# Second expert layer of a two-layer model: slot rows and results by indirect transfers, batches 0 to 2 as one group, batch 3 alone, joined waits

## The chip, the cores and the metric

The kernel runs on one core of one Trainium2 chip. A core has five engines that run their own instruction streams and meet at semaphores: TensorE (PE, matmuls and transposes), VectorE (DVE), ScalarE (ACT), GpSimd (POOL) and SyncE (SP), and sixteen DMA engines that all queues share. The metric is the device time of the whole kernel in microseconds, as a median of runs.

## The reference

The input is 4 batches of 512 tokens with 128 channels, float32. Two layers follow one another, and each has an attention half and an expert half, both with an adaptive layer norm in front and a gated residual behind. Only the second layer's expert half is touched:

```
h = layernorm(x) * (1 + cb) + sb
probs = softmax(h @ Wr)                   # 8 experts
topk_probs, topk_experts = top_k(probs, 2)
e_flat = topk_experts.reshape(B, T*2)     # each token twice, in token order
pos  = how many earlier entries of the batch chose the same expert
keep = pos < 80                           # capacity of an expert for a batch
buf[e, b, pos] = h of the token           # kept entries only
y = relu(buf @ W1[e] + b1[e]) @ W2[e] + b2[e]      # 128 -> 512 -> 128
out[token] = sum over its two choices of keep * topk_prob * y[e, b, pos]
x = x + gb * out
```

So 4 x 512 x 2 entries go into 8 experts x 4 batches x 80 slots, and come back.

## The kernel before, in words

One list, `ORDER`, holds all stages by name, and every engine walks through it and runs its own part of each stage. So the order of the list is the order of each engine's queue: an engine that waits holds up everything that stands behind it in the list. `attention_stages` writes 16 steps a layer (4 batches x 4 groups of heads). Step s computes the transposed scores of step s (`scores_k`, PE, then ten exponentials on ACT), the scores of step s+3 for the row maxima (`scores_q`, PE, then reductions on DVE), the product of step s-1 with the values (`weigh`, PE), and `max_turn` for step s+2, in which POOL sends the maxima to DRAM and back into the operand tile by three small transfers and waits for the first in between. Other stages are spread between them as extras: the routing of a batch (norm, logits, softmax, top two, one-hot rows) runs one or two batches behind the attention, and for the second layer `position` counts on PE how many earlier tokens chose each expert.

The expert half of layer two is done by matmuls alone. `prepare(b)` runs on DVE: `split_gates` (four small operations) and `split_rows` (four on 128x512) cut gates and rows into three bfloat16 parts, and `fill_slots` builds one-hot matrices token -> slot, 128x640 four times. `dispatch(b, k)` multiplies rows and one-hot matrices (24 matmuls a batch, L820); `slots_turn` transposes the one-hot matrices on PE (L828) and copies them out on ACT (L507); `slot_weights` gathers the gates by matmul (L837). Then come the experts, one after another, with all four batches side by side, 320 columns: `expert_hidden` (four blocks, L847), `expert_out` (L854), `expert_turn` (transposes into `pvb`, L865; then five DVE operations that weigh the result and cut it into three parts), and `combine(e)` (48 matmuls, L879), which adds the weighed rows into the four batches' tokens in PSUM. Only four experts' weights fit (`W_SLOTS`): expert e+4 is loaded when e is done. `finish(b)` multiplies by the gate and adds to x, two DVE operations a batch, and SP stores the batch.

PE hands PSUM banks out in turn: `next_bank` waits, before it gives a bank, for the reader of its last use. `scores_k` takes two banks a couple. `weigh` waits for the exponentials that it reads, by `READY[j]`.

The order at the end of layer two: step 15 of the attention; `now` (the last `weigh`, `weigh_copy`, `normalise` of step 14, the routing of batch 2), mixed into `tail` (`normalise` of step 15, `out_turn`, `project`, norm, logits and routing of batch 3) the dispatch of batches 0 to 2; dispatch of batch 3; experts; `finish`.

## Time and profile before

| what | value |
|---|---|
| median of 3 runs | 691.83 us (691.79 to 697.78) |
| profiled execution, its own time | 694.0 us |
| its span, first to last instruction | 692.2 us |
| granted TensorE clock, mean | 0.902 of full speed |
| PE busy | 588.7 us, 85% |
| DVE busy | 450.1 us, 65% |
| ACT busy | 323.2 us, 47% |
| POOL busy | 97.7 us, 14% |
| chain that ended last, by engine | PE 58%, DVE 26%, ACT 6%, issue 6%, DMA 3%, POOL 1% |

Time is counted from the span's start. A busy share is an average over stages with different limits; the windows by stage and the chain of waits say which engine ends a stage. The chain is followed back from the last instruction: at each step to what released it, or to the instruction before it on its engine.

### The profile page before, as it was taken

To read this page: it belongs to the slowest core of one execution; us is meant where nothing else is said; L and a number is where in the kernel's file an instruction comes from. 1 tells how busy PE (TensorE), PEld (TensorE's weight loads), DVE (VectorE), ACT (ScalarE), POOL (GpSimd) and SP (SyncE) were. 2 spreads that over 40 slices of the span, in tenths; PEclk is the share of its full clock that TensorE was granted. 3 is DMA by queue.
4 is the path that set the end of the run, shared out by engine and by line. 5 is a ranking of instruction groups with operands and counts; after the bars stand their busy time and mean duration, and the time that the engine had idled before them with its cause. 6 is when DMAs were issued, how large, how long until landed. Compare 5 with 4: busy or idle time off the path is not lost.

```text
span 692.2 us, 15719 instructions
## 1 busy us (share of the span) xinstructions
PE 588.7 (85%) x6356; PEld 370.9 (54%) x6356; DVE 450.1 (65%) x1213; ACT 323.2 (47%) x594; POOL 97.7 (14%) x161
## 2 busy tenths in 40 slices
PE   4776989879987879999998968989898787899995
PEld 2444545445543437767675644545454343776884
DVE  4779797978894314544568497987869554552436
ACT  1211565735666613335432437675556651654430
POOL 5004232131121000000100122211111110000000
PEclk9655799989999869999999988999989997989999
DMA  7454622312000000002423152141100000001212
GB/s 204 119 170 121 175 66 82 86 44 66 28 5 5 1 0 1 1 1 68 122 67 106 36 141 78 52 122 49 51 4 5 5 1 1 1 2 32 62 31 62
DMA packets 43279, 39.34 MB, mean 57 GB/s; under 512 B 5692, under 2 KB 40892, under 8 KB 43196
## 3 DMA queue, kind: packets, MB, share of 16 engines
q1 hardware_dynamic: 40136, 37.54, 19.2%
q0 software_dynamic: 3072, 0.80, 0.6%
q8 instruction: 51, 0.84, 0.5%
q14 instruction: 20, 0.16, 0.1%
HBM read 24.03 MB, written 14.22 MB: 55 GB/s over the span
## 4 chain that ended last, share of the span: by engine, by line
PE 58%; DVE 26%; ACT 6%; issue 6%; DMA 3%; POOL 1%; SPq 0%; DVEq 0%; ACTq 0%
PE bank L799 9%; PE pvb L724 8%; PE pair L808 8%; PE bank L700 4%; DVE negmax L1066 3%; DVE negmax L1064 3%; PE pair L671 3%; PE bank L854 3%; DVE negmax L1060 3%; PE pair L879 2%; PE bank L820 2%; ACT pw L456 2%; PE bank L847 2%; DVE xn L980 2%; PE pair L750 2%
## 5 line engine op out<-in xcount | busy, mean ns | idle before, releaser
L456 ACT ACTIVATE pw<-bank 128x512 f32<-128x512 f32 x320 | 173.8, 597 | 110.5 <-PE bank L706 110.2
L724 PE MATMUL pvb<-pw,vaug 128*32 128x512 f32 (+3 forms) x1024 | 104.6, 488 | 7.6 <-ACT oT L478 7.2
L671 PE MATMUL pair<-kop,qop 55*128 55x384 bf16 (+3 forms) x512 | 74.7, 323 | 21.5 <-DVE negmax L1068 10.7
L700 PE MATMUL bank<-qop,kop 55*128 55x384 bf16 (+3 forms) x512 | 72.9, 316 | 22.6 <-ACT pw L456 21.7
L1064 DVE TENSOR_REDUCE negmax<-pair 128x2 f32<-128x1024 f32 x64 | 78.0, 1219 | 5.8 <-PE pair L677 4.5
L1215 DVE SCALAR_TENSOR_TENSOR xn<-pair,gate,xn 128x128 f32<-128x128 f32 x128 | 36.0, 344 | 65.0 <-PE pair L808 65.0
L494 ACT ACTIVATE pw<-bank,rest 128x512 f32<-128x512 f32 x64 | 43.6, 686 | 74.1 <-PE bank L799 74.0
L1066 DVE TENSOR_REDUCE negmax<-pair 128x2 f32<-128x768 f32 x64 | 61.0, 954 | 16.6 <-PE pair L677 16.4
L700 PEld LDWEIGHTS bank<-qop,kop 55*128 55x128 bf16 x512 | 27.6, 95 | 82.2 <-issue 43.6
L808 PEld LDWEIGHTS pair<-w,pw 128*128 128x128 f32 x512 | 62.3, 192 | 16.5 <-issue 14.2
L799 PE MATMUL bank<-hT,w 128*128 128x512 f32 x128 | 66.0, 642 | 0.0
L808 PE MATMUL pair<-w,pw 128*128 128x128 f32 x512 | 62.5, 275 | 0.7 <-DVE negmax L1068 0.7
L677 PEld LDWEIGHTS pair<-bits,wide 64*128 64x128 bf16 x1024 | 49.1, 101 | 15.2 <-issue 4.9
L706 PEld LDWEIGHTS bank<-bits,wide 64*128 64x128 bf16 x1024 | 48.3, 99 | 13.4 <-issue 2.8
L677 PE MATMUL pair<-bits,wide 64*128 64x64 bf16 x1024 | 53.4, 198 | 0.0
L706 PE MATMUL bank<-bits,wide 64*128 64x64 bf16 x1024 | 52.4, 195 | 0.0
L368 POOL DMA_DIRECT2D qop<-scr_m x64 | 33.3, 525 | 72.0 <-DMA scr_m<-mT 71.7
L363 POOL DMA_DIRECT2D scr_m<-mT x32 | 18.1, 567 | 177.9 <-ACT mT L466 177.9
L671 PEld LDWEIGHTS pair<-kop,qop 55*128 55x128 bf16 x512 | 26.9, 97 | 30.1 <-DVE negmax L1068 11.7
L1060 DVE TENSOR_REDUCE negmax<-pair 128x4 f32<-128x1024 f32 x32 | 39.0, 1219 | 2.8 <-PE pair L677 2.8
L799 PEld LDWEIGHTS bank<-hT,w 128*128 128x128 f32 x128 | 23.6, 202 | 20.2 <-issue 19.7
L724 PEld LDWEIGHTS pvb<-pw,vaug 128*32 128x32 f32 x1024 | 22.1, 113 | 21.9 <-ACT oT L478 9.5
(177 smaller groups left out, 852.2 us busy)
## 6 DMA issues: line engine op xcount, KB each, us to landing
qop<-scr_q SPq DMA_DIRECT2D x64, 102.0 KB
scr_q<-parts SPq DMA_DIRECT2D x48, 128.0 KB, 2.4
scr_k<-parts SPq DMA_DIRECT2D x48, 128.0 KB, 2.4
kop<-scr_k SPq DMA_DIRECT2D x64, 96.0 KB
w<-in_L_ffn_W SPq DMA_DIRECT2D x16, 256.0 KB, 3.3
x<-in_L_attn_x SPq DMA_DIRECT2D x4, 256.0 KB, 7.6
qop<-scr_m POOLq DMA_DIRECT2D x64, 6.0 KB, 2.1
w<-in_L_ffn_W SPq DMA_DIRECT2D x1, 1024.0 KB, 9.8
```

Of the source, the lines that this page charges most:

```text
L456: nc.scalar.activation(pw[:, (s % 2) * ST_UNITS + 2 * k + v,:], src[:], ACT.Exp, scale=SCALE)\
L494: nc.scalar.activation(pw[:, (n % 3) * FC[0] + f,:], src[:], ACT.Relu, bias=b1[0][:, e, f:f + 1]).then_inc(hidden0, 1)
L671: mm(u[:, v, c0:c0 + n], qop[rows, b % 2, 2 * g + pr, i * P:(i + 1) * P], kop[rows, b % 2, 2 * g + pr, 0:n], start=True, stop=False)
L677: last = mm(u[:, v, at:at + HALF], halves(v, half), mask_q[rows, rows], start=False, stop=(half == 1))
L700: mm(dst[v][:, c0:c0 + n], kop[rows, b % 2, 2 * g + pr, j * P:(j + 1) * P], qop[rows, b % 2, 2 * g + pr, j * P:T], start=True, stop=False)
L706: last = mm(dst[v][:, at:at + HALF], halves(v, half), mask_k[rows, rows], start=False, stop=(half == 1))
L724: last = mm(pvb[32 * h:32 * h + 32, j * P:T], vaug[:, b * NI + j, col:col + 32], pw[:, (s % 2) * ST_UNITS + slot, c0:c0 + T - j * P], star ...
L799: mm(dst[:], w1_0[:, e, f * P:(f + 1) * P], hT[:, b * T:(b + 1) * T], start=True, stop=True).then_inc(bank_full, 1)
L808: last = mm(u[:, 0, i * C:(i + 1) * C], pw[:, (n % 3) * FC[0] + f, i * P:(i + 1) * P], w2_0[:, e, f,:], start=(f == 0), stop=(f == FC[0] - 1))
L1060: V.tensor_reduce(nm[:,:,:, 1], u[:].rearrange("p r (j n) -> p r j n", j=2), AX, ALU.max, negate=True).then_inc(reduced, 1)
L1064: V.tensor_reduce(nm[:,:, pr, 3], u[:], AX, ALU.max, negate=True).then_inc(reduced, 1)
L1066: V.tensor_reduce(nm[:,:, pr, 2], u[:,:, 0:384], AX, ALU.max, negate=True)\
```

## The change

Rows go to slots and results to tokens by indirect transfers, which POOL issues: each partition's row goes to a row of a DRAM table whose number stands in a small tile. `routed` takes the place of `xn`: 132 columns, of which the last four hold twice the token's number, its two weights and its first expert. Two DRAM tables are filled by SP at the start of layer one: `slot_rows` (2560 rows x 528 B) with 8192, `token_rows` (4096 rows x 512 B) with zero; a row number past the table is dropped.

`position(b)` on DVE now works out `slot_at` (eight small operations; `away` and the gate products fall away). `scatter(b)` on POOL, right behind it in the list, issues eight indirect transfers of 128 rows (four tiles, two choices). SP waits for them and loads the batch's slots back as `fetched` (80 partitions x 8 x 528 B). `dispatch(b, k)` is now four transposes, and `slot_weights(b)` six small DVE operations on `fetched`. `expert_home(g, e)` on POOL issues one indirect transfer of 80 rows for each batch of the group, from one of four buffers (`Y_BUFFERS`). At the end SP loads `token_rows` back, 512 KB a batch, and `finish(b)` adds a token's two rows and then x. `prepare`, `slots_turn`, `combine` and the cutting into three parts are gone. The experts run twice: over batches 0 to 2 (240 columns), then over batch 3 (80 columns). All eight experts' weights are resident; those of 4 to 7 are loaded after the attention, into slots of `pw`.

The joined waits: `next_couple` waits once where both banks have the same semaphore, and `weigh` waits once a step, for all ten exponentials, ahead of j = 0.

```diff
+GROUPS = ((0, 1, 2), (3,))
+Y_BUFFERS = 4
...
@@ SP, layer one, behind the loads of its expert weights
+                    sp.wait_ge(blanks, 2)
+                    sp.dma_start(slot_rows.rearrange("(r p) c -> p r c", p=P),
+                                 blank[:, 0,:].unsqueeze(1).to_broadcast([P, SLOTS // P, ROW])).then_inc(blank_slots, 16)
+                    sp.dma_start(token_rows.rearrange("(r p) c -> p r c", p=P),
+                                 blank[:, 1, 0:C].unsqueeze(1).to_broadcast([P, 2 * NT, C])).then_inc(blank_tokens, 16)
                 write_parts(L, 2)
...
-            for e in range(W_SLOTS, NE):
-                load_expert(e)
+            for b in range(B):
+                if b == B - 1:
+                    sp.wait_ge(pv_done, LAYERS * STEPS)
+                    for e in range(W_SLOTS, NE):
+                        load_expert(e)
+                sp.wait_ge(scattered[b], 16 * 2 * NI)
+                if b:
+                    sp.wait_ge(buf_ready, 2 * b)
+                    sp.wait_ge(slot_w_ready, b)
+                sp.dma_start(fetched[:], slot_rows.rearrange("(e b n) c -> b n e c", e=NE, b=B)[b]).then_inc(row_in, 16)
+            for n in range(len(GROUPS) * NE - Y_BUFFERS, len(GROUPS) * NE):
+                sp.wait_ge(homed[n % Y_BUFFERS], homes(n))
+            for b in range(B):
+                sp.dma_start(back[:, b].rearrange("p i k c -> p i (k c)"),
+                             token_rows.rearrange("(b i p k) c -> b p i (k c)", b=B, i=NI, k=2)[b]).then_inc(back_in[b], 16)
...
@@ POOL
+            def scatter(b):
...
+                pool.wait_ge(rows_ready, b + 1)
+                for t in range(b * NI, (b + 1) * NI):
+                    for k in range(2):
+                        pool.indirect_dma_start(out=slot_rows, out_offset=bass.IndirectOffsetOnAxis(slot_at[:, k, t:t + 1], 0),
+                                                in_=routed[:, t,:], in_offset=None, bounds_check=SLOTS - 1,
+                                                oob_is_err=False).then_inc(scattered[b], 16)
+            def expert_home(g, e):
...
+                pool.wait_ge(y_ready, 2 * (n + 1))
+                for nth, b in enumerate(GROUPS[g]):
+                    pool.indirect_dma_start(out=token_rows, out_offset=bass.IndirectOffsetOnAxis(home[:, b, e:e + 1], 0),
+                                            in_=y_rows[n % Y_BUFFERS][:, nth * C:(nth + 1) * C], in_offset=None,
+                                            bounds_check=2 * B * T - 1, oob_is_err=False).then_inc(homed[n % Y_BUFFERS], 16)
...
@@ PE
-                dst = [next_bank(weights, first + v + 1) for v in range(2)]
+                dst = next_couple((weights, first + 1), (weights, first + 2))
...
                     if gs >= 1:
                         pe.wait_ge(pv_copied, gs)
-                pe.wait_ge(weights, ST_UNITS * gs + READY[j])
+                    pe.wait_ge(weights, ST_UNITS * (gs + 1))
...
             def dispatch(b, k):
                 dst = next_bank(buf_ready, 2 * b + k + 1)
+                if k == 0:
+                    pe.wait_ge(row_in, 16 * (b + 1))
+                for j in range(4):
+                    last = nc.tensor.transpose(dst[:, j * CAPACITY:(j + 1) * CAPACITY], fetched[:, 4 * k + j, 0:C],
+                                               ident[0:CAPACITY, 0:CAPACITY])
...
@@ DVE
+            def expert_turn(g, e):
...
+                if n >= Y_BUFFERS:
+                    v.wait_ge(homed[n % Y_BUFFERS], homes(n - Y_BUFFERS))
+                V.tensor_tensor(y, pvb[0:CAPACITY, 0:nb * C].rearrange("p (b c) -> p b c", b=nb),
+                                slot_w[:, e, bs].unsqueeze(2).to_broadcast([CAPACITY, nb, C]), ALU.mult).then_inc(y_ready, 1)
+                v.wait_ge(y_ready, 2 * n + 1)
+                V.tensor_tensor(y, y, gates[0:CAPACITY, B:2 * B, 1,:][:, bs], ALU.mult).then_inc(y_ready, 1)
...
             def finish(b):
+                v.wait_ge(back_in[b], 16)
+                V.tensor_tensor(upd[:], back[:, b,:, 0,:], back[:, b,:, 1,:], ALU.add).then_inc(summed, 1)
+                V.tensor_tensor(xb, xb, upd[:], ALU.add).then_inc(x_done, 1)
...
@@ order of the stages
+    return out + ([("gate_turn", b), ("acc_start", b)] if L == 0 else [("position", b), ("scatter", b)])
...
+    def dispatch(b):
+        return [("dispatch", b, 0), ("dispatch", b, 1), ("slot_weights", b)]
+    out += attention_stages(1, {0: later[3][:6], 1: later[3][6:11], 2: later[3][11:], 10: dispatch(0), 14: dispatch(1)})
...
+    every = [(g, e) for g in range(len(GROUPS)) for e in range(NE)]
+    experts = [[("expert_hidden", *every[0])]]
+    for n in range(len(every) + 1):
+        experts.append(([("expert_hidden", *every[n + 1])] if n + 1 < len(every) and every[n + 1] != (1, 0) else []) +
+                       ([("expert_out", *every[n])] if n < len(every) else []) +
+                       ([("expert_turn", *every[n - 1]), ("expert_home", *every[n - 1])] if n else []))
+    out += now + tail[:-2] + dispatch(2) + experts[0] + experts[1] + tail[-2:]
+    out += sum(experts[2:NE + 1], []) + dispatch(3) + [("expert_hidden", 1, 0)] + sum(experts[NE + 1:], [])
```

`tail[-2:]` is `position` and `scatter` of batch 3; `now` ends with those of batch 2.

## Rows read from the trace of the kernel before

**Rows 1.** Windows: length, busy PE, PEld, DVE, ACT, POOL, granted clock, DMA share, GB/s.

```profile
582.00:603.00 21.00, 19.57 (x178) 15.12 (x177) 7.62 (x29) 9.30 (x13) 1.26 (x2) 0.87 0.01 2
603.00:623.00 20.00, 17.44 (x225) 13.71 (x223) 11.93 (x43) 10.87 (x15) 0.00 (x0) 0.83 0.01 2
623.00:684.00 61.00, 58.85 (x521) 46.98 (x521) 23.94 (x42) 21.77 (x41) 0.00 (x0) 1.00 0.13 36
```

**Rows 2.** Chain that ended last, from 581 us: start, length in us, engine, tile, line.

```profile
581.77 3.26 PE bank L820 x12
...
585.88 2.51 PE bank L820 x12
588.42 0.62 ACT pw L500
...
620.18 3.64 ACT qop L507 x4
...
665.46 2.68 PE pair L879 x48
668.14 0.44 PE pvb L865 x4
668.58 2.15 PE bank L854 x8
670.74 2.15 PE bank L847 x8
...
688.80 0.69 DVE x L1108
```

**Rows 3.** Timeline: batch 2's positions, batch 3's norm and logits; start, length.

```profile
581.80 0.19 DVE L1201 TENSOR_TENSOR pos<-pair,away 128x32 f32<-128x32 f32 x1
...
595.76 0.23 POOL L348 TENSOR_SCALAR ve<-mv 128x4 f32<-128x4 f32 x1 [32.54 <-DVE mv L972]
...
601.35 1.03 PE L762 MATMUL pair<-rest,hT 128*128 128x8 f32 x8 [1.02 <-ACT hT L410]
```

**Rows 4.** POOL's own transfers: duration ns min/median/max by line; issue to landing.

```profile
L363 POOL DMA_DIRECT2D scr_m<-mT x32: 530/536/759, 55.3 to 548.5; - x32
DMA to landing us min/median/max: 1.6/1.7/6.0
...
L368 POOL DMA_DIRECT2D qop<-scr_m x64: 508/525/557, 57.9 to 551.0; - x64
DMA to landing us min/median/max: 1.8/2.1/5.9
```

**Rows 5.** Chain: sixteen weight loads and matmuls of 128 columns, float32, at full clock.

```profile
400.83 2.07 PE pair L808 x16
```

**Rows 6.** SP's loads of 256 KB, us to landing; windows with DMA share, GB/s last.

```profile
w<-in_L_ffn_W SPq DMA_DIRECT2D x16, 256.0 KB, 3.3
...
75.00:80.00 5.00, 4.82 (x32) 1.81 (x30) 3.92 (x8) 1.15 (x3) 0.56 (x1) 0.61 1.00 256
80.00:85.00 5.00, 4.51 (x84) 2.39 (x86) 4.86 (x11) 4.28 (x8) 1.04 (x2) 1.00 0.36 98
```

**Rows 7.** Timeline: POOL arithmetic beside a DVE operation with two SBUF inputs.

```profile
560.79 3.00 DVE L1265 TENSOR_TENSOR slots<-rest,pos 128x640 bf16<-128x640 f32 x4
...
560.98 0.70 POOL L348 TENSOR_SCALAR ve<-mv 128x4 f32<-128x4 f32 x1 [9.49 <-DVE mv L972]
...
561.75 1.47 POOL L350 TENSOR_TENSOR rstd<-ve,negh 128x4 f32<-128x4 f32 x1
```

**Rows 8.** Timeline: PE, POOL and SP where the attention meets the change.

```profile
105.95 0.26 SPq L289 DMA_DIRECT2D qop<-scr_q  x1
...
521.31 1.07 PE L724 MATMUL pvb<-pw,vaug 128*32 128x512 f32 x8 [0.15 <-ACT oT L478]
...
541.52 0.21 PE L787 MATMUL pair<-sel,bits 128*128 128x8 bf16 x2 [1.98 <-DVE negmax L1068]
...
548.51 0.53 POOL L363 DMA_DIRECT2D scr_m<-mT  x1 [6.62 <-ACT mT L466]
```

More of the change, by code:

```diff
@@ L58 @@
 WHERE = {(2 * pr + v, j): (2 * k + v, c0) for k, jobs in enumerate(COUPLES) for pr, j, c0 in jobs for v in range(2)}
-READY = [max(WHERE[h, j][0] for h in range(GH)) + 1 for j in range(NI)]
 PACKS = dict(
@@ L382, in split_part @@
                         .then_inc(split[n], 1)
-            work = dict(far_rows=far_rows, clear=clear, stat=stat, lat=lat, max_turn=max_turn, split_part=split_part)
+            work = dict(far_rows=far_rows, clear=clear, stat=stat, lat=lat, max_turn=max_turn, split_part=split_part,
+                        scatter=scatter, expert_home=expert_home)
             for name, *at in ORDER:
@@ L818, in dispatch @@
-                for i in range(NI):
-                    for part in range(3):
-                        last = mm(dst[:, 0:4 * CAPACITY], rows[:, part, i,:], slots[b % 2][:, i, 4 * k:4 * k + 4,:],
-                                  start=(i + part == 0), stop=(i == NI - 1 and part == 2))
-                last.then_inc(bank_full, 1)
-            def slots_turn(b, i):
-                dst = next_bank(slotsT_ready, NI * b + i + 1)
-                tb = dst[0:CAPACITY,:].bitcast(BF16)
-                for e in range(NE):
-                    last = nc.tensor.transpose(tb[:, e * P:(e + 1) * P], slots[b % 2][:, i, e,:], identb[:])
-                last.then_inc(bank_full, 1)
@@ L869, in combine @@
[L869 to L884 removed]
+                    pe.wait_ge(y_ready, 2 * n - 1)
@@ L886, in _ @@
+                pe.wait_ge(yT_ready, n + 1)
+                for nth in range(len(GROUPS[g])):
+                    last = nc.tensor.transpose(pvb[0:CAPACITY, nth * C:(nth + 1) * C],
+                                               oT4[:, e % 2, nth * CAPACITY:(nth + 1) * CAPACITY], ident[:])
+                last.then_inc(y_turned, 1)
             work = dict(modulation=modulation, gate_factors=gate_factors, low_rank=low_rank, turn=turn, lat=lat,
```

311 lines of the change are left out of this document (135 added, 176 removed).

## The prediction

> **What bounds the kernel now.** I read the windows by stage first, then the chain that ended last, then the timelines of the last 110 us, and last the transfers that POOL issues itself. The windows show that the stretch which the change rewrites is PE's: from 623 to 684 us PE is busy 58.9 of 61 us at full clock, while DVE and ACT have a third of that and POOL nothing [rows 1]. Between 582 and 623 PE has 37.0 of 41 us at 0.83 to 0.87 of the clock [rows 1]. The chain says what PE does there: an expert costs a period of 2.68 (combine) + 0.44 (turn) + 2.15 (out) + 2.15 (hidden) = 7.42 us, eight times, and ahead of the experts stand dispatch blocks of 3.26 and 2.51 and slot copies of 3.64 us [rows 2]. The last DVE operation ends at 689.5, the span at 692.2: 2.7 us for the last store [rows 2].
>
> **Removed.** Combine, 8 x 2.68 = 21.4 us of PE on the chain. The dispatch matmuls, slot transposes and copies ahead of the experts fall away, and so does `prepare` on DVE.
>
> **Added: 64 indirect transfers on POOL**, 32 of 128 rows (`scatter`) and 32 of 80 (`expert_home`). None is in the trace. The nearest rows are POOL's own plain transfers: 525 ns with 24 pieces of 256 B (L368), 536 with 48 (L363), by the shapes of the tiles [rows 4]. From below, POOL's cost hardly grows with the pieces: 0.54 us. From above, it grows in proportion to them: 0.536 x 128/48 = 1.43 and 0.536 x 80/48 = 0.89. A row that is looked up costs more than a plain piece, so I lean to the upper half: 1.1 us for a scatter, 0.8 for a home. A transfer lands 1.7 to 2.1 us after issue [rows 4]; I take 2.
>
> **The chain at the end of the attention, step by step.** Batch 2's positions are read until 582.0 [rows 3]. Without `prepare`, 6 us of DVE in step 14, I put that 1 us earlier (between 6 earlier and 3 later: `position` and `slot_weights` add DVE work in steps 8 to 14). `position(2)` adds seven small operations at about 0.2 each, the price of the old one [rows 3]: 582.0 - 1.0 + 1.4 = 582.4. Eight scatters: 582.4 + 8.8 = 591.2. Landed 593.2. SP's fetch of 338 KB: 256 KB took 3.3 [rows 6], so 3.5: **596.7**.
>
> Beside it batch 3 goes to its logits, which end at 602.4 now [rows 3]. Off that path come the block of 3.26 ahead of `normalise` and about 1.6 of the 2.51 ahead of `out_turn` [rows 2], and some 1.6 more of slot transposes and copies ahead of `turn`: 6.5. On it come `position(2)` ahead of `normalise` on DVE, 1.3 of it uncovered, and POOL: `stat(3)`, at 595.8 now [rows 3], stands behind the eight scatters and waits about 0.8 for them. 602.4 - 6.5 + 1.3 + 0.8 - 1.0 = **597.0**. So fetch and logits end together. `dispatch(2)` is eight transposes at 0.44 for four [rows 2], 0.9, and an ACT copy of 0.62 [rows 2]: experts start at **598.5**; now the last slot copies, 3.64 us from 620.2, still run beside the first expert's first block [rows 2].
>
> **The experts.** Group 0 has 240 of 320 columns: three quarters of 2.15 + 2.15 + 0.44 = 3.55, times 8 = 28.4. Group 1 has 80 columns. A quarter would be 1.2 us an expert; but each matmul still loads 128 columns of weights, and sixteen float32 loads with matmuls of 128 columns take 2.07 [rows 5], so from above 2.07 + 0.11 = 2.2. I take 2.2: 17.4 in all (lower end 9.5). `position(3)` and `dispatch(3)` with its copy cut in with 0.5 + 1.5. PE ends at 598.5 + 28.4 + 2.0 + 17.4 = **646.3**. Behind it stand an ACT copy, two DVE products, the last home and its landing: 0.6 + 0.5 + 0.6 + 2.0 = 3.7: 650.0.
>
> Does POOL keep up? `position(3)` follows two hiddens and one out, 598.5 + 4.8; its DVE part ends near 605.3; `scatter(3)` near 614.1. Homes of expert 0 have been ready since 602 to 608, but stand behind it. Then 24 x 0.8 = 19.2 brings POOL to 633.3, about when PE turns the last expert of the group. The fifth turn, near 620, needs the first buffer, landed at 614.1 + 2.4 + 1.2 = 617.7: covered by 2 us. `dispatch(3)` needs its fetch at 614.1 + 2 + 3.5 = 619.6 and is reached near 627: covered by 8.
>
> **The way back.** SP loads 4 x 512 KB. The first: 3.3 for 256 KB and 1.0 for as much again at 256 GB/s [rows 6]; three more at 2.0: 10.4. The last `finish` is two operations of 0.69 [rows 2], 1.4, then the same 2.7 for the store. 650.0 + 10.4 + 1.4 + 2.7 + 0.5 for semaphores = **665**. The load back is new on the path and stands in place of nothing.
>
> **What I cost at nothing, and its cover.** (1) The joined waits. `weigh` at j = 0 already waits for ACT's copy of `pvb` [rows 8], and that copy stands behind the last exponentials of the same step in ACT's queue; so waiting for all ten adds nothing. As a gain: PE's idle time there is ended by that copy; at most its 0.15 us [rows 8] in 32 steps, 5 us. I take 0. (2) The blanks: 1.35 + 2.10 MB at 256 GB/s are 13.4 us of all DMA engines, on SP's queue behind layer one's weights, which are through by about 82 [rows 6]: done by 96, ahead of batch 2's operand loads at 105.95 [rows 8], by 10 us. Without that cover up to 13. (3) `scatter(0)` and `(1)` in POOL's queue: `max_turn` stands behind them. The tighter case: positions of batch 1 at 541.5 on PE [rows 8], rows ready near 545, scatters until 553.8, so `max_turn(15)`, at 548.5 now [rows 8], comes 5 us late; its scores are one and a half steps of about 10 us away, of which its two trips take 5. Covered. `dispatch(1)` needs its fetch at 553.8 + 5.5 = 559.3, and PE gets there near 560: no cover. At 1.43 a scatter it is 2.6 late, on PE and, through `slot_weights`, on DVE.
>
> **A rule against the change.** A 128x4 product on POOL took 1.47 us and an addition 0.70 while DVE ran `fill_slots` [rows 7]; the addition took 0.23 elsewhere [rows 3]. So DVE can hold POOL up, by about 0.45 an instruction. The Trainium skill, SBUF — State Buffer, "Who interferes with whom", says that some DVE operations share a port pair with GpSimd and that the descriptors of a GpSimd DMA can't be written meanwhile; the rows agree for POOL's arithmetic, and no transfer of POOL's shows it here (minima and medians lie within 20 ns of each other, the longest is 759 ns) [rows 4]. By the rows' medians the sum stays 665; by that rule it is the second rival's.
>
> **Rivals.** *POOL becomes the bound.* An indirect transfer costs more than in proportion, since each row's number is read and checked against a bound. Let each cost T. `scatter(2)` ends at 582.4 + 8T; from there to the rows of batch 3 are 14.1 (591.2 to 605.3 above); then 8 scatters, 32 homes, a landing of 2.0 and the way back, 10.4 + 1.4 + 2.7 + 0.5: in all 613.5 + 48T. That meets 692.2 at T = 1.64, three times the plain transfer; at T = 2.0 it gives 710. For it: 64 transfers on one engine, nothing measured. Against: from 24 to 48 pieces the plain one grew by 11 ns [rows 4]. Chance 0.23.
> *DVE holds the transfers up* by 0.45 each: 1.55 and 1.25. 582.4 + 14.1 + 16 x 1.55 + 32 x 1.25 + 17.0 = 678. Against: in group 0 DVE runs only two operations an expert. Chance 0.12.
> *The blanks lose their cover* and cost the whole 13: 678. For it: the DMA engines were busy all the time from 75 to 80 [rows 6], and `max_turn`'s trips then take up to 6 us [rows 4]. Chance 0.05.
>
> **How the numbers follow.** Forecast: a span of 665. The profiled execution took 694.0 with a span of 692.2, and the median of the runs is 691.8, so the median lies 0.4 under the span: 665 again, within rounding. Chance 0.57; its own range 655 to 677 (group 1 at the lower price -8; fetch, attention and scatters at the upper price +3 to +12). Better than 655: 0.03. What a measurement tells from no change is about 1%, 7 us: faster means under 685. Faster: 0.57 + 0.12 + 0.05 + 0.03 = 0.77, less 0.01 for several at once. Of the first rival's 0.23, T between 1.5 and 1.8 is "same", 0.05; slower 0.19. The range 655 to 700 holds the forecast, the two middle rivals and a third of the first: 0.57 + 0.17 + 0.07 = 0.81.
>
> **What would show it.** Indirect transfers on POOL of 0.5 to 1.4 us; experts starting near 598; 3.5 us an expert in group 0 and 2.2 in group 1; no PE wait for `homed` through DVE; 10 us from the last landing to the last load. Wrong if POOL is busy without a gap from 583 to the end (first rival), if POOL's transfers lengthen beside DVE (second), or if the first layer's step 5 starts late (third).

## The result: 10 us faster, less than half of the gain that was forecast

| what | before | changed kernel |
|---|---|---|
| median, runs side by side | 691.81 us | 681.33 us (680.53 to 681.85) |
| ratio, 95% interval | | 0.9858 (0.9811 to 0.9905) |
| the same comparison on a second chip | 689.73 us | 677.07 us, 0.9851 (0.9801 to 0.9902) |
| span of the profiled execution | 692.2 us | 678.9 us |
| granted TensorE clock, mean | 0.902 | 0.868 |
| PE, DVE, POOL busy | 588.7, 450.1, 97.7 us | 559.5, 421.4, 158.8 us |

The forecast was 665, with a range of 655 to 700. The direction and the range held; 16 of the 27 us of gain didn't come. Single executions of one kernel lie more than 1% apart here, and those of a slower state are left out of the ratios, so small differences are read below as distances within one execution.

The windows of the changed kernel, with the stretches of [rows 1] as far as they still exist:

```profile
582.00:603.00 21.00, 11.63 (x54) 8.86 (x54) 6.33 (x30) 1.60 (x4) 9.22 (x10) 0.57 0.32 87
603.00:623.00 20.00, 19.11 (x96) 16.48 (x95) 6.50 (x37) 11.48 (x27) 7.13 (x8) 0.85 0.20 61
623.00:665.00 42.00, 34.07 (x214) 30.42 (x212) 11.89 (x34) 19.71 (x58) 30.59 (x33) 0.86 0.15 37
665.00:679.00 14.00, 0.00 (x0) 0.00 (x0) 5.53 (x8) 0.00 (x0) 0.00 (x0) 0.50 0.72 228
```

In [rows 1] PE had hardly a gap after 623. Now it idles 8 of 42 us there, while POOL, which had nothing to do, is busy for 30.6; and from 582 to 603 PE is busy for 11.6 us instead of 19.6, at a clock of 0.57 instead of 0.87.

The chain that ended last (start, length, engine, tile, line) answers to [rows 2]:

```profile
593.13 0.97 POOL slot_rows L394
594.41 0.97 POOL slot_rows L394
595.76 1.05 POOL rstd L416
596.91 1.12 DVE routed L1029 x4
598.17 1.10 PE bank L672 x4
600.22 1.85 PE pair L838 x8
602.06 1.16 PE bank L899 x8
604.12 5.89 PE bank L911 x16
...
634.24 2.41 DMA token_rows<-rot,home
641.78 2.60 DMA token_rows<-full,home
652.72 2.17 DMA token_rows<-rot,home
...
663.89 2.16 DMA token_rows<-rot,home
666.13 3.99 DMA kop<-token_rows
```

Where PE's blocks of 2.68, 0.44 and 2.15 us stood, the chain now runs from landing to landing of POOL's transfers. It enters through POOL as well: batch 3's norm (`rstd`) stands right behind `scatter(2)`.

The price of POOL's transfers, by groups (count, busy us, mean ns, then idle time ahead of them and what ended it), from 560 us on; this answers to [rows 4]:

```profile
L394 POOL DMA_INDIRECT slot_rows<-routed,slot_at x16 | 16.0, 1003 | 43.8 <-DVE slot_at L1271 39.5 <-issue 4.3
L406 POOL DMA_INDIRECT token_rows<-rot,home x16 | 15.0, 940 | 5.5 <-issue 4.3 <-DVE rot L1316 1.2
L406 POOL DMA_INDIRECT token_rows<-full,home x16 | 14.6, 912 | 5.7 <-issue 4.3 <-DVE full L1316 1.4
```

A scatter took 1.00 us, a home 0.91 to 0.94, and between any two stands a further 0.30 us in which POOL waits for nothing that the profile shows (4.3 us of "issue" over 14 gaps). So the pitch is 1.28 and 1.22 us; forecast were 1.1 and 0.8. The waits from 613 to 665 (who <- for whom, total, times, longest) show who pays:

```profile
DVE full L1313 <- DMA token_rows<-full,home: 9.1, 4, 3.3
DVE rot L1313 <- DMA token_rows<-rot,home: 8.3, 3, 3.1
POOL token_rows L406 <- issue: 8.5, 28, 0.3
PE pvb L931 <- DVE rot L1313: 2.9, 3, 1.4
```

DVE waits 17.4 us until a home has left its buffer (`homed`), and PE waits for DVE. POOL itself waits for hardly anything but its own 0.30 us: from 613.74 to 659.70 it works without a break, and its last home ends at 664.80.

**The balance** by the profiled execution, against the forecast 665: `scatter(2)` starts at 585.3 instead of 582.4 (+2.9); from there to the start of the last home 78.6 us (to 663.89) instead of 65.6 (650.0 less 2.0 for the landing is 648.0; less 582.4; +13.0); from there to the end of the span 15.0 instead of 17.0 (-2.0). Together +13.9, and 678.9 it is. The 13.0 in the middle are what the experiments were made for.

### The profile page after: what moved, and what is told of

Read it like the earlier page. It is cut to its first block, busy times and chain, and to the rows that moved or that the text cites. A ratio compares the mean times of both kernels' runs of the same rounds, so it can differ in the third digit from the quotient of the medians.

```text
span 678.9 us, 14663 instructions
## 1 busy us (share of the span) xinstructions
PE 559.5 (82%) x5781; PEld 350.5 (52%) x5781; DVE 421.4 (62%) x1187; ACT 315.7 (47%) x618; POOL 158.8 (23%) x227
## 4 chain that ended last, share of the span: by engine, by line
PE 51%; DVE 19%; issue 8%; POOL 4%; ACT 4%; DMA 2%; POOLq 0%; DVEq 0%; ACTq 0%; SPq 0%
PE pvb L800 9%; PE bank L875 8%; PE pair L884 8%; PE bank L776 5%; DVE negmax L1115 3%; PE pair L747 3%; DVE negmax L1113 3%; ACT pw L523 2%; DVE negmax L1109 2%; PE pair L810 2%; POOL token_rows L406 2%; PE bank L782 2%; POOL slot_rows L394 2%; PE pair L838 1%; PE pair L826 1%
## 5 line engine op out<-in xcount | busy, mean ns | idle before, releaser
L800 PE MATMUL pvb<-pw,vaug 128*32 128x512 f32 (+3 forms) x1024 | 106.1, 494 | 7.6 <-ACT oT L545 7.2
L747 PE MATMUL pair<-kop,qop 55*128 55x384 bf16 (+3 forms) x512 | 75.4, 326 | 19.6 <-DVE negmax L1117 10.2
L776 PE MATMUL bank<-qop,kop 55*128 55x384 bf16 (+3 forms) x512 | 74.5, 323 | 20.6 <-ACT pw L523 19.5
L1285 DVE SCALAR_TENSOR_TENSOR routed<-pair,gate,routed 128x128 f32<-128x128 f32 x128 | 36.0, 344 | 61.8 <-PE pair L884 61.8
L1115 DVE TENSOR_REDUCE negmax<-pair 128x2 f32<-128x768 f32 x64 | 61.0, 954 | 18.4 <-PE pair L753 18.3
L875 PE MATMUL bank<-hT,w 128*128 128x512 f32 x128 | 62.7, 615 | 0.0
L434 POOL DMA_DIRECT2D qop<-scr_m x64 | 33.4, 527 | 71.9 <-DMA scr_m<-mT 71.9
L394 POOL DMA_INDIRECT slot_rows<-routed,slot_at x32 | 32.0, 1000 | 52.2 <-DVE slot_at L1271 43.6
L414 POOL TENSOR_SCALAR ve<-mv 128x4 f32<-128x4 f32 x16 | 3.6, 227 | 152.8 <-DVE mv L1021 152.7
## 6 DMA issues: line engine op xcount, KB each, us to landing
token_rows<-blank SPq DMA_DIRECT2D x1, 2048.0 KB, 14.4
```

Source lines behind the costliest of these rows:

```text
L394: pool.indirect_dma_start(out=slot_rows, out_offset=bass.IndirectOffsetOnAxis(slot_at[:, k, t:t + 1], 0), in_=routed[:, t,:], in_offset=No ...
L747: mm(u[:, v, c0:c0 + n], qop[rows, b % 2, 2 * g + pr, i * P:(i + 1) * P], kop[rows, b % 2, 2 * g + pr, 0:n], start=True, stop=False)
L776: mm(dst[v][:, c0:c0 + n], kop[rows, b % 2, 2 * g + pr, j * P:(j + 1) * P], qop[rows, b % 2, 2 * g + pr, j * P:T], start=True, stop=False)
L800: last = mm(pvb[32 * h:32 * h + 32, j * P:T], vaug[:, b * NI + j, col:col + 32], pw[:, (s % 2) * ST_UNITS + slot, c0:c0 + T - j * P], star ...
L875: mm(dst[:], w1_0[:, e, f * P:(f + 1) * P], hT[:, b * T:(b + 1) * T], start=True, stop=True).then_inc(bank_full, 1)
L1115: V.tensor_reduce(nm[:,:, pr, 2], u[:,:, 0:384], AX, ALU.max, negate=True)\
```

## The experiments

### Is POOL the bound at the end?

*Homes of batches 1 and 2 left out.*

```diff
-                for nth, b in enumerate(GROUPS[g]):
+                for nth, b in enumerate(GROUPS[g][:1]):
```

> The changed kernel without the homes of batches 1 and 2 (16 of 32 transfers; the results of those two batches are left out of the sum), all else as it was. Theory (POOL sets the end): POOL loses 16 x 1.22 = 19.5 us and falls behind PE; the end is then PE's: first expert block at 604.1, group 1 from 636.9 on in steps of 2.05, last home near 656, kernel near 672. Rival (PE or DVE sets the end): no change, 680 to 682.

Measured: 674.4 us, 0.9805 (0.9757 to 0.9853); span 672.0. Up to 636 us its trace lies within 0.1 us of the changed kernel's; then the last home ends at 657.8 instead of 664.8, and no wait of DVE for a home is left in the list of waits:

```profile
656.91 0.91 POOL L406 DMA_INDIRECT token_rows<-rot,home  x1 [0.30 <-issue]
```

So POOL's queue, with all that hangs on it, costs **7.0 us** between these two executions; the ratios lie 0.5% apart, 3 to 4 us, which is no more than their intervals. Some 5.5 of the 7.0 are POOL's own work, which has no break until 659.70; 1.5 are two gaps at the end, in which POOL waits for results while PE stands at half clock (below). The other 6 of the 13.0 aren't POOL's queue behind `scatter(3)`. In the run without the homes they lie at these places: 2.7 ahead of the first expert block (18.8 us behind the start of `scatter(2)` instead of 16.1), 2.4 from there to group 1 (32.8 instead of 30.4, the first two blocks at half clock), 0.8 from there to the last home.

*The same rows in fewer transfers.* Group 0's 240 slots of an expert are consecutive rows of the table, so they can go home as 2 x 120 rows instead of 3 x 80:

```diff
+FULL = 120
+PARTS = ((0, 1), (3,))
...
-                for nth in range(len(GROUPS[g])):
-                    last = nc.tensor.transpose(pvb[0:CAPACITY, nth * C:(nth + 1) * C],
-                                               oT4[:, e % 2, nth * CAPACITY:(nth + 1) * CAPACITY], ident[:])
+                rows = (FULL, CAPACITY)[g]
+                for nth in range(len(PARTS[g])):
+                    last = nc.tensor.transpose(pvb[0:rows, nth * C:(nth + 1) * C],
+                                               oT4[:, e % 2, nth * rows:(nth + 1) * rows], ident[:])
...
```

The part that is left out fetches numbers, weights and gates in the new layout.

> The changed kernel with the 240 slots of an expert in group 0 sent home as two transfers of 120 rows instead of three of 80 (24 homes instead of 32, the same rows; the numbers and weights are fetched by two more loads, and DVE works them out once for the group). Theory (a transfer has a price of its own, about 0.9 us and 0.30 between two, and hardly depends on its rows): a home of 120 rows takes 0.95 to 1.0, POOL loses about 9 us and falls behind PE, last home near 657 instead of 664.8, kernel 673 to 675. Rival (the price goes with the rows): 1.36 us each, POOL ends as late as before, 680 to 682.

> Homes of 120 rows alone, once more beside the others on the same chip. If POOL's queue at the end is what set the changed kernel's time: again 8 to 12 us below the changed kernel (677.1 on this chip, 681.3 on the first), 667 to 670. If the first four executions were only executions at a high clock: 672 or more.

Measured: 669.64, 0.971 (0.964 to 0.978), and again 671.77, 0.9741 (0.9693 to 0.9788): the first below the 673 to 675 that were expected, the second 1.8 above the 667 to 670. The groups of the second (from 560 us):

```profile
L424 POOL DMA_INDIRECT token_rows<-full,home x12 | 11.7, 976 | 5.3 <-issue 2.7 <-DVE full L1349 1.1 <-DVE rot L1346 1.1
L424 POOL DMA_INDIRECT token_rows<-rot,home x12 | 11.6, 970 | 4.4 <-issue 3.4 <-DVE rot L1349 1.1
```

The mean over 120- and 80-row transfers is 0.97 us: half as many rows again cost 0.09 us more (1.00 in the timeline against 0.91). Nearly all of the price belongs to the transfer and not to its rows. From the start of `scatter(2)` to the end of the last home it is 71.9 us in both profiled executions, about as in the run that left half of the homes out (72.5), and 79.5 in the changed kernel. A small part isn't POOL's: with two transposes and shorter products an expert of group 0 takes 3.47 us instead of 3.58, and group 1 starts 0.6 earlier behind the first block.

### Why did the experts start late, and `scatter(3)` with them?

The timeline of the changed kernel (the engine's idle time ahead stands in brackets):

```profile
596.91 1.11 DVE L1029 TENSOR_SCALAR routed<-x,mv,rstd 128x128 f32<-128x128 f32 x4 [1.55 <-POOL rstd L416]
...
604.12 5.89 PE L911 MATMUL bank<-bufT,w 128*128 128x240 f32 x16 [0.89 <-issue]
...
605.30 0.19 DVE L1228 TENSOR_TENSOR sel<-oh 128x32 bf16<-128x32 f32 x1
...
611.47 0.19 PE L863 MATMUL pair<-sel,bits 128*128 128x8 bf16 x2
...
613.74 1.10 POOL L394 DMA_INDIRECT slot_rows<-routed,slot_at  x1 [16.94 <-DVE slot_at L1271]
```

Batch 3's choice is there at 605.5, but PE counts positions only at 611.47, behind two expert blocks at half clock and one out block; POOL idles 16.9 us meanwhile.

*The order alone.*

```diff
-    out += now + tail[:-2] + dispatch(2) + experts[0] + experts[1] + tail[-2:]
+    two = dispatch(2)
+    out += now + tail[:-2] + two[:2] + tail[-2:] + two[2:] + experts[0] + experts[1]
```

> The changed kernel with one move in the list of stages: position and scatter of batch 3 stand ahead of the first expert's blocks instead of behind two of them. Theory (POOL sets the end: from scatter(3) on, its 40 transfers follow one another without a gap, at 1.28 and 1.22 us each): scatter(3) starts near 607.9 instead of 613.7, although the first expert block starts about 2 us later, the last home ends near 659 instead of 664.8, and the kernel takes about 675.5 instead of 681.3. Rival (PE sets the end, POOL is only busy beside it): the expert blocks start 2 us later, so 681 to 683.

Measured: 687.68, 0.9959 (0.9924 to 0.9995): a miss. In the profiled execution `scatter(3)` starts 22.7 us behind `scatter(2)` instead of 28.5, the 5.8 us that were expected. But that execution (692.31) is the slowest of its ten, and there PE ran group 1 at 0.50 of the clock, busy without a gap, 3.55 us an expert instead of 2.05 (window):

```profile
650.00:665.00 15.00, 15.00 (x74) 15.00 (x74) 3.20 (x10) 7.18 (x22) 8.21 (x9) 0.50 0.10 26
```

The last home ended 83.9 us behind the start of `scatter(2)` instead of 79.5. The mean clock of all ten lies at 0.851 to 0.868, and that of the changed kernel's executions at 0.866 to 0.883, so the same can have taken the gain from the others; no trace of them shows it.

*The clock alone.* PE gets 39 matmuls that nothing reads, into its gaps:

```diff
+            def warm(n):
+                pe.wait_ge(pv_copied, LAYERS * STEPS)
+                for _ in range(n):
+                    mm(pvb[:], identb[:], packs["bits"][:, 0:512], start=True, stop=True)
...
+    now.insert(-2, ("warm", 10))
+    busy = {"normalise": 3, "out_turn": 3, "project": 20, "turn": 3}
+    tail = sum([[t] + ([("warm", busy[t[0]])] if t[0] in busy else []) for t in tail], [])
```

> The changed kernel with 39 added bfloat16 matmuls of 128x512 into the idle value bank between 580 and 600 us, in the gaps in which PE waits for batch 2's choice, for batch 3's transposed results, its norm and its row turn; nothing reads them. Theory (PE's clock stood at half between 584 and 610 because PE had been idle ahead and in between, and this delays batch 3's rows): granted clock near 1.0 in 584 to 610, the projection 3.4 instead of 5.8 us, logits 1.0 instead of 1.85, the first two expert blocks 3.2 instead of 5.9; scatter(3) starts 5 to 7 us earlier, and the kernel takes 674 to 676. Rival (the clock falls whatever PE does there): the added matmuls run at half clock too, and the kernel takes 681 to 686.

Measured: 680.15, 0.9869 (0.9823 to 0.9914): no gain over the changed kernel. The clock came only in part: 1.00 from 580 to 597, but 0.53 from there to 603, and the first two expert blocks took 6.12 us, where 3.2 were expected. Batch 3's norm had its statistics 2.9 us earlier (7.2 instead of 10.1 behind the start of `scatter(2)`). Then (timeline, with the changed kernel's line 596.91 above to compare):

```profile
590.72 0.37 DVE L1026 BATCH_NORM_AGGREGATE mv<-stats 128x2 f32<-128x6 f32 x4
...
594.34 1.04 POOL L416 TENSOR_TENSOR rstd<-ve,negh 128x4 f32<-128x4 f32 x1
...
595.49 1.11 DVE L1034 TENSOR_SCALAR routed<-x,mv,rstd 128x128 f32<-128x128 f32 x4 [4.40 <-POOL rstd L416]
```

DVE's wait for POOL grew from 1.55 to 4.40 us: `rstd` stands behind the eight transfers of `scatter(2)`. PE at half clock and POOL's queue ended within 0.1 us of one another, and each hid the other. What half clock costs in the first expert blocks no run shows by taking it away: in all of them these blocks took 5.0 to 6.4 us.

*All three: the added matmuls, `rstd` behind the fifth of `scatter(2)`'s transfers, and `position(3)` and `scatter(3)` ahead of `dispatch(2)`.* The lines of the added matmuls stand above and are left out here.

```diff
+    now[-1] = ("scatter", 2, slice(0, 5))
+    tail.insert([t[0] for t in tail].index("stat") + 1, ("scatter", 2, slice(5, 8)))
...
-    out += now + tail[:-2] + dispatch(2) + experts[0] + experts[1] + tail[-2:]
+    out += now + tail + dispatch(2) + experts[0] + experts[1]
```

> The changed kernel with POOL's 64 transfers as they were, but the second stretch of them earlier: added matmuls, batch 3's rstd behind the fifth transfer of scatter(2), position and scatter of batch 3 ahead of dispatch(2). Theory (POOL sets the end from scatter(3) on, and batch 3's rows were late for two reasons at once, PE at half clock and the rstd behind scatter(2); either alone hid the other): scatter(3) starts at 599 to 602 instead of 613.7, homes begin with the first result near 613 and need 32 x 1.22 = 39 us, last home near 653 to 656, kernel 669 to 673. Rival (added matmuls alone gave 0 to 1 us at scatter(3); the other two add nothing because the experts still start at 603): 678 to 681.

> Homes of 120 rows, and with them the edits that bring batch 3's rows and the experts forward (added matmuls, rstd behind the fifth transfer of scatter(2), position and scatter of batch 3 ahead of dispatch(2)); the way back as in the changed kernel. Theory (with POOL out of the way, PE's late and half-clocked start is the next bound): scatter(2) to the last home 73 instead of the 72 to 74 of homes of 120 rows alone only if the experts still start at the fetch of batch 2; otherwise 3 to 5 us less than that run, 665 to 667 beside its 669.6. Rival (the experts start when batch 2's fetch lands, 19 us behind the start of scatter(2), in both): within 1.5 us of the run with homes of 120 rows alone.

Measured: with POOL's 32 homes 677.91, 0.982 (0.9767 to 0.9874), where 669 to 673 were expected; with homes of 120 rows 669.81, 0.9726 (0.9679 to 0.9773), against 671.77 for these alone. In both, `scatter(3)` starts 18.6 us behind `scatter(2)` instead of 28.5: POOL was ready ten us earlier, and the time hardly moved. For the homes of 120 rows the rival named the reason. From the start of `scatter(2)` to the first expert block it takes 19.8 us with the edits, 19.0 with packed homes alone, 18.8 in the changed kernel. With the edits these are eight transfers with `rstd` between them (12.5), landing and SP's turn (1.2), the fetch (4.1, for which `dispatch(2)` waits now), the dispatch and its copy (2.0). So there is a third chain, the fetch of batch 2, and the last home ends 72.0 us behind the start of `scatter(2)` with the edits and 71.9 without: in the changed kernel the same 4.1 behind its issue at 596.55 end at 600.6, and the logits let `dispatch(2)` start at 601.9. The late start is the price of eight scatters and a fetch, and nothing that was moved shortened it. With 32 homes there is more: in the profiled execution (687.24, the slowest of four) PE ran group 1 at 0.50 again, 3.55 us an expert, and the last home ended 82.9 us behind the start of `scatter(2)`. The other three executions have no trace.

### The second attention

In the changed kernel `max_turn(15)` left POOL at 551.14, directly behind `scatter(1)`, 15.1 us after `max_turn(14)` (11.0 before), and batch 2's positions were read 1.6 us later than before.

```diff
-    return out + ([("gate_turn", b), ("acc_start", b)] if L == 0 else [("position", b), ("scatter", b)])
+    return out + ([("gate_turn", b), ("acc_start", b)] if L == 0 else [("position", b)] + ([("scatter", b)] if b != 1 else []))
...
-    out += attention_stages(1, {0: later[3][:6], 1: later[3][6:11], 2: later[3][11:], 10: dispatch(0), 14: dispatch(1)})
+    out += attention_stages(1, {0: later[3][:6], 1: later[3][6:11], 2: later[3][11:], 10: dispatch(0), 13: [("scatter", 1)]})
...
+    now[-2:-2] = dispatch(1)
```

> The changed kernel with scatter(1) behind max_turn(15) in POOL's queue (it stood ahead of it) and dispatch(1) after the last attention step, where PE waits for batch 2's choice anyway, instead of in step 14. Theory (the second attention was 2.5 us ahead of the kernel before at step 10 and 3.6 behind at step 15, because scatter(1) held up max_turn(15) by 2.6 us and dispatch(1) took 1.6 us of PE): steps 14 and 15 come 3 to 5 us earlier, positions of batch 2 are read near 579 to 580 instead of 583.5, and the kernel takes 676 to 678. Rival (the loss is the granted clock, 0.50 to 0.78 from 550 to 570, which falls whatever stands in POOL's queue): positions of batch 2 stay at 583 and the kernel at 680 to 682.

> The edit of scatter(1) behind max_turn(15) and dispatch(1) after step 15 once more, in more rounds: its four executions lay between 675 and 687, so it isn't settled. Theory (the profiled execution was right: max_turn(15) at 543.6 instead of 551.1): 3 to 6 us below the changed kernel beside it. Rival (what the attention gains comes back as half clock in the expert stage, 0.50 from 636 to 650): within 2 us of it.

Measured: 680.89, 0.9886 (0.9805 to 0.9967), and again 681.36, 0.9861 (0.9806 to 0.9915), beside 0.9851 for the changed kernel on that chip. `max_turn(15)` did come earlier (8.8 us after `max_turn(14)` in both), and the time didn't move. That fits a delay that was covered, as the prediction had it, but the two profiled executions don't prove it: `scatter(2)` starts at 576.6 in the first and at 587.1 in the second. Executions of the very same kernel differ too. First the one above (span 678.9), then the one on the second chip (span 675.6), by the start of `scatter(1)` and the windows from 550 to 570:

```profile
541.06 1.09 POOL L394 DMA_INDIRECT slot_rows<-routed,slot_at  x1 [2.02 <-DVE slot_at L1271]
550.00:560.00 10.00, 9.62 (x62) 5.12 (x66) 1.64 (x4) 3.01 (x7) 2.60 (x4) 0.72 0.18 42
560.00:570.00 10.00, 9.28 (x82) 3.68 (x83) 3.25 (x19) 6.79 (x13) 1.29 (x2) 0.50 0.01 2
...
538.90 1.08 POOL L394 DMA_INDIRECT slot_rows<-routed,slot_at  x1 [2.02 <-DVE slot_at L1271]
550.00:560.00 10.00, 9.53 (x98) 5.75 (x96) 3.78 (x18) 4.80 (x9) 2.20 (x4) 0.92 0.17 36
560.00:570.00 10.00, 8.68 (x97) 4.16 (x96) 1.93 (x8) 6.53 (x13) 0.14 (x1) 0.83 0.01 2
```

PE is about equally busy, but at 0.72 and 0.50 of the clock in the one and 0.92 and 0.83 in the other; `scatter(2)` starts at 585.3 and 581.8. Of these 3.5 us, 2.2 are there at `scatter(1)` already; up to it PE is busy 18.4 us at 0.91 from 460 to 480 in the one and 17.9 at 1.00 in the other. So the +2.9 of the balance is no fixed cost of the change: it comes and goes between executions, along with the granted clock; two traces don't show more.

> The changed kernel once more, as the measure for the kernels beside it: single executions of it and of the kernel before have lain up to 1% apart. If its time follows the mean granted clock of an execution (25 executions of the kernel before: 685 at 0.916 to 692 at 0.902, about 3.6 us for 0.01), executions of it lie between 678 and 685 with the slower ones at the lower clock; otherwise no order by clock is seen.

Measured: 677.07; its executions lie at 675.4 to 677.6 with clocks of 0.877 to 0.883, and at 682.4 and 682.8 with 0.878 and 0.866. The order by clock is weak within this kernel; over 25 executions of the kernel before it is clearer (684.9 at 0.916, 690.5 to 691.8 at 0.901 to 0.907).

The profile of the first run of the moved scatter shows the same thing at the other end (windows):

```profile
604.00:620.00 16.00, 16.00 (x86) 13.95 (x85) 4.55 (x9) 9.93 (x24) 11.67 (x12) 1.00 0.20 51
620.00:632.00 12.00, 11.01 (x71) 9.94 (x71) 4.26 (x12) 6.42 (x17) 8.95 (x11) 0.95 0.11 30
632.00:650.00 18.00, 18.00 (x88) 17.98 (x87) 3.40 (x10) 8.19 (x25) 13.21 (x15) 0.50 0.12 31
```

This execution (span 673.4) reached the experts 8.7 us earlier than the first one of the changed kernel, and then PE ran nearly all of group 1 at 0.50 of the clock, busy without a gap: 3.55 us an expert (639.52, 643.06, 646.61 for the starts of three hidden blocks) instead of 2.05. It is no single case. In all eight profiled executions with 32 homes PE falls to half clock within group 1, before its work is done; in none of the seven with 24 or 16 homes does it. The changed kernel's last stretch, and then the homes of 120 rows:

```profile
655.00:665.00 10.00, 6.26 (x28) 5.61 (x28) 2.87 (x10) 1.96 (x6) 6.36 (x7) 0.50 0.10 28
...
636.00:655.00 19.00, 16.43 (x134) 15.50 (x133) 5.46 (x18) 11.43 (x40) 12.42 (x14) 1.00 0.13 34
```

In five of the eight (the changed kernel, twice, among them) DVE waited for homes and PE had gaps ahead of the fall; in the other three it had hardly any. What decides it wasn't tried. It is a rival that stays open for the edits that brought `scatter(3)` or the attention forward without taking homes away: what they gained can have gone into half clock.

### The way back

*Batches 0 to 2 are loaded back as soon as group 0's homes have landed*, with 32 homes, and with homes of 120 rows:

```diff
-            for n in range(len(GROUPS) * NE - Y_BUFFERS, len(GROUPS) * NE):
-                sp.wait_ge(homed[n % Y_BUFFERS], homes(n))
-            for b in range(B):
+            for g, bs in enumerate(GROUPS):
+                for n in range((g + 1) * NE - Y_BUFFERS, (g + 1) * NE):
+                    sp.wait_ge(homed[n % Y_BUFFERS], homes(n))
+                for b in bs:
                     sp.dma_start(back[:, b].rearrange("p i k c -> p i (k c)"),
...
```

> The changed kernel with one edit in SP's queue: the results of batches 0 to 2 are loaded back and stored as soon as the homes of group 0 have landed, and only batch 3 waits for those of group 1. Theory (behind the last home stand one landing, four loads and four finishes of 1.5 us, of which three can run beside the homes of group 1): last store 4 to 5 us earlier, kernel 676 to 678. Rival (the loads back run beside the homes and slow POOL's transfers or their landing down by as much): 680 to 682.

> Homes of 120 rows and batches 0 to 2 loaded back as soon as group 0's homes have landed, their finishes behind the last expert. Theory (early loads brought nothing with 32 homes because each home's landing, for which DVE and so the next result wait, grew beside the loads, 3.8 us instead of 2 to 3; with POOL ahead no result waits for a landing): 3.5 to 4.5 us below the run with homes of 120 rows alone, 664 to 666. Rival (the loads hold up the last homes as before): within 1.5 us of it.

Measured: 679.66, 0.987 (0.9782 to 0.9958), no gain over the changed kernel that stands out of the spread; with packed homes 668.15, 0.9691 (0.9638 to 0.9744), 3.6 us below these alone. In both the last home is followed by some 10 us instead of 14. But with 32 homes the last home itself ended 1.9 us later, counted from the start of `scatter(2)`: 1.2 because DVE waited longer for homes to land beside the loads (the longest landing took 6.1 us instead of 3.9), and 0.7 because POOL's last two transfers started while DVE ran `finish`, and took 1.35 and 1.21:

```profile
DVE full L1314 <- DMA token_rows<-full,home: 12.6, 5, 3.8
...
664.50 1.35 POOL L407 DMA_INDIRECT token_rows<-rot,home  x1 [1.06 <-DVE rot L1317]
```

The wait was 9.1 us, longest 3.3, in the changed kernel. With packed homes one short wait for a landing is left:

```profile
DVE rot L1347 <- DMA token_rows<-rot,home: 1.0, 1, 1.0
```

The traces account for the 3.6: the end behind the last home is 4.5 us shorter than with packed homes alone, and the last home 1.0 later. The two intervals overlap, so the ratios alone wouldn't show it.

### The joined waits alone, on the kernel before

```diff
-                dst = [next_bank(weights, first + v + 1) for v in range(2)]
+                dst = next_couple((weights, first + 1), (weights, first + 2))
...
-                pe.wait_ge(weights, ST_UNITS * gs + READY[j])
+                    pe.wait_ge(weights, ST_UNITS * (gs + 1))
```

> The kernel before with the joined waits alone: two banks of a couple waited for at once, and one wait a step for all ten exponentials. The prediction: no effect, since PE waits for the copy of the value bank anyway, 691.8 (gain of at most 5). Rival (the 2.5 us by which the changed kernel is ahead at step 8 of the second attention come from the joined waits): 689 to 690. Other rival: the first products of a step wait for the last exponentials and lose time: 693 or more.

Measured: 689.92 against 689.71, 1.0003 (0.9978 to 1.0028). No effect.

### All edits together

> The changed kernel with five edits: homes of 120 rows; batches 0 to 2 finished early; the added matmuls of the clock run; batch 3's rstd on POOL behind the fifth of scatter(2)'s eight transfers instead of behind all of them; position and scatter of batch 3 ahead of dispatch(2). Theory (POOL's queue sets the end twice: its rstd behind scatter(2), and its last 40 transfers): rstd of batch 3 near 592.5 instead of 596.8, scatter(3) starts near 600 to 603 instead of 613.7 and is done before the first results, PE sets the end of the experts near 650, the way back shrinks from 14 to about 9, kernel 658 to 664. Rival (what is taken off POOL comes back as half clock on PE between 597 and 660, as in the run with position moved alone): 668 to 674.

> All edits together: scatter(1) behind max_turn(15) and dispatch(1) late; added matmuls; batch 3's rstd behind the fifth transfer of scatter(2); position and scatter of batch 3 ahead of dispatch(2); homes of 120 rows; batches 0 to 2 loaded back early, their finishes behind the last expert on DVE, where it waits for batch 3's load anyway. Theory: 3 to 7 us below the 665.6 of the kernel without the first edit, 659 to 663. Rival (the granted clock takes it back): 664 to 667.

The first has packed homes, early loads back, the added matmuls, `rstd` behind the fifth transfer and `position(3)` first: 665.59, 0.9649 (0.9582 to 0.9716), between the 658 to 664 that were expected and the rival's 668 to 674. The second adds the edits of the attention and puts the three early finishes behind the last expert: **664.14, 0.9627 (0.9579 to 0.9676)**, within its rival's range. It is the fastest of all, 26 us under the kernel before and 13 under the changed kernel by the medians of that chip (677.07), 15 by the ratios. Most of this is packed homes (7.6 to 9.7, the two ratios 0.9741 and 0.971 against 0.9851, of 689) and early loads back (3.6). What the other edits add, 2 to 4 us by the ratios, is within the intervals.

## Why the prediction was wrong, step by step

**Two steps failed, and the larger** is "Does POOL keep up?": "24 x 0.8 = 19.2 brings POOL to 633.3". The 24 homes of group 0 took from 624.3 to 653.6, 29.3 us, and the buffers' cover of 2 us was gone. The mechanism is the first rival's, at a price that it held to be harmless: it gave 613.5 + 48T and named T = 1.64, where it meets the kernel before. The point that mattered was where it overtakes the forecast, 613.5 + 48T = 665, that is T = 1.07. The forecast's own prices make a mean of (16 x 1.1 + 32 x 0.8) / 48 = 0.9; measured were (16 x 1.28 + 32 x 1.22) / 48 = 1.24. A margin of 0.17 us a transfer stood against bounds of 0.54 to 1.43. By the rival's formula 1.24 gives 673. The rest to 678.9 is `scatter(2)`'s later end (3.1), the longer way from there to `scatter(3)` (18.4 instead of 14.1) and 1.5 of gaps at the end, less 2.9 behind the last home, within rounding.

The other step is the start of the experts, which were to run at full clock from 598.5 on. Without POOL's queue the kernel would still have taken 672.0, 7 above the forecast (the run without 16 homes): `scatter(2)` 2.9 later, the first block 2.7 and the first two blocks 2.4 beyond the sum, 0.8 in group 1, less 2.0 at the end, within rounding. So the range held by luck in part: errors of 7.0 and 7 added up and stayed inside it.

**The price.** The scatter lay within its bounds, the home did not (upper bound 0.89, with the gap 1.22). "It grows in proportion to them" was the wrong shape: 80, 120 and 128 rows cost 0.91, 1.00 and 0.97 to 1.00. And the 0.30 us between two transfers stood in no bound: the plain transfers of [rows 4] follow one another without it (two of L368 in 1.04 us).

**Experts at 598.5**: 604.1, 5.6 late. Of this 2.9 are the execution's own lag at `scatter(2)`. The rest came over the logits, which ended at 602.1 (the fetch was there at 600.6): the eight scatters (10.1 instead of 8.8) held `rstd` up, the logits took 1.85 us at half clock instead of 1.03, and `dispatch(2)` with its copies 2.1 instead of 1.5. The half clock was not in the sum at all: from 584 to 604 PE had gaps and got 0.50 to 0.59, where it had 0.71 to 1.00 before; the first two blocks took 5.89 us instead of some 3.2 (two of the later ones take 3.6).

**`scatter(3)` at 605.3**: 613.7. The prediction put it "two hiddens and one out" behind the experts' start, 4.8 us; at half clock these took 7.4.

**Experts' prices**: right. 3.58 us an expert in group 0 where PE wasn't held up (forecast 3.55), 2.05 in group 1 at full clock (forecast 2.2), where a quarter of the columns would have been 1.2; that fits the weight loads of [rows 5], which were busy 13.5 of 16 us there (640 to 656, in the run without 16 homes). At half clock it was 3.55, a price that the forecast didn't have.

**Way back**: 15.0 instead of 17.0, from the start of the last home. The loads went faster than 256 GB/s (some 350 in the window); after the first (3.99 us to land) each finish of 1.5 us ended after its load.

**At no cost**: joined waits, right (1.0003). Blanks, right: they landed in 14.4 and 15.5 us, the second `max_turn` behind their issue sent its maxima back 4.5 us later than before (95.9 against 91.4), and the fourth stands at 115.5 in both. `scatter(1)` ahead of `max_turn(15)`: 4 us of delay there, and none in the time when it was taken away; whether cover or half clock hid it stays open. `dispatch(1)` "no cover": PE showed no wait for its rows.

**The second rival** (DVE holds POOL up) is real, but small. Timeline of the run with all edits but the attention's: the home of 1.26 us started while `finish` ran, whose two inputs lie in SBUF; the last home had no such company:

```profile
646.70 0.69 DVE L1362 TENSOR_TENSOR x<-x,upd 128x512 f32<-128x512 f32 x1
646.91 1.26 POOL L424 DMA_INDIRECT token_rows<-full,home  x1 [1.14 <-DVE full L1354]
...
652.66 0.91 POOL L424 DMA_INDIRECT token_rows<-rot,home  x1 [0.59 <-issue]
```

In the changed kernel three of the last 40 transfers started while DVE multiplied by the gates (0.55 us, both inputs in SBUF), and these three took 1.13 to 1.17: 0.7 us in all, where the rival had 0.45 for each of the 48 in its sum. Eleven others met such a product only after they had started, and none of them lengthened. One of each:

```profile
631.37 0.55 DVE L1316 TENSOR_TENSOR full<-full,gates 80x384 f32<-80x384 f32 x1
631.59 1.13 POOL L406 DMA_INDIRECT token_rows<-rot,home  x1 [0.31 <-issue]
...
640.57 0.91 POOL L406 DMA_INDIRECT token_rows<-full,home  x1 [0.30 <-issue]
641.22 0.55 DVE L1316 TENSOR_TENSOR rot<-rot,gates 80x384 f32<-80x384 f32 x1
```

The Trainium skill, SBUF — State Buffer, "Who interferes with whom", says that a DVE operation with two SBUF inputs contends with GpSimd's reads, and that one with at most one SBUF input doesn't, outside DVE's 2-port modes. These rows agree, with the addition that here it mattered only where the product ran at a transfer's start; a home that started at 626.73 beside a product of DVE from PSUM took 0.91.

**What would show it** named the sign: "POOL is busy without a gap from 583 to the end", and "no PE wait for `homed` through DVE" as the mark of the forecast. The second failed as the first rival would have it. The first came only in part: POOL was idle from 596.8 to 613.7 and without a gap from there to 659.7.

## What to carry to other kernels

Price an operation that you have never seen as a fixed cost and a gap, not in proportion to its size, and ask at which price it becomes the bound of the *forecast*, not at which it undoes the gain: here that margin was 0.17 us times 48. When 64 small transfers move to one engine, count transfers first; packing the same rows into three quarters of the homes was worth more than any reordering. Ends that lie within 1.5 us of one another (PE at half clock, `rstd` behind `scatter(2)`, batch 2's fetch) hide each other, and undoing one of them shows nothing. And look at the granted clock before an edit is judged: here time that was gained ahead could come back as half clock behind.

## What the runs showed that was not expected

- An indirect transfer costs POOL about 0.9 to 1.0 us from 80 to 128 rows, and 0.30 us pass between two of them.
- With less work on PE its mean clock fell from 0.902 to 0.868: half clock in the gaps from 584 to 604, and half clock at the end of group 1, in all eight profiled executions with 32 homes and in none of the seven with fewer.
- Two executions of one kernel differed by 3.5 us at the same place (585.3 and 581.8), 2.2 of them ahead of 541, with the clock at 0.91 or 1.00 from 460 to 480 and at 0.50 to 0.72 or 0.83 to 0.92 from 550 to 570.
